# A Swin block on one core: the loop over the blocks of windows written out as a straight line

## The edit

`run_steps` writes out all steps from -3 to 130 on every engine. A `Block` no longer carries a loop counter, so each count, address and place in the bias tile is a constant of the program. The stages and their order are the same.

```diff
--- before.py
+++ after.py
@@ -35,39 +35,34 @@
 
 
 AHEAD, BEHIND = 3, 3
-UNROLL = 4
+RING = 4
 FIRST_STEP, LAST_STEP = -AHEAD, BLOCKS - 1 + BEHIND
-FULL_FIRST = BEHIND + 3
-FULL_STEPS = (BLOCKS - AHEAD - FULL_FIRST) // UNROLL * UNROLL
-FULL_END = FULL_FIRST + FULL_STEPS
 assert CH * 128 == INNER == MLP_DIM
 
 
 class Block:
 
 
-    def __init__(self, base, i=None):
-        self.base, self.i = base, i
+    def __init__(self, base):
+        self.base = base
 
     def __add__(self, n):
-        return Block(self.base + n, self.i)
+        return Block(self.base + n)
 
     def __sub__(self, n):
-        return Block(self.base - n, self.i)
+        return Block(self.base - n)
 
     def exists(self):
 
-        return self.i is not None or 0 <= self.base < BLOCKS
+        return 0 <= self.base < BLOCKS
 
     def is_block(self, number):
 
-        return self.i is None and self.base == number
+        return self.base == number
 
     def count(self, per_block, more=0):
 
-
-        c = per_block * self.base + more
-        return min(c, per_block * BLOCKS) if self.i is None else self.i * (per_block * UNROLL) + c
+        return min(per_block * self.base + more, per_block * BLOCKS)
 
     def ring(self, size):
 
@@ -75,23 +70,17 @@
 
     def rounds(self):
 
-        r = self.base // UNROLL
-        return r if self.i is None else self.i + r
+        return self.base // RING
 
 
 def some(count):
 
-    return not isinstance(count, int) or count > 0
+    return count > 0
 
 
 def run_steps(eng, step):
 
-    for s in range(FIRST_STEP, FULL_FIRST):
-        step(Block(s))
-    with eng.Fori(0, FULL_STEPS // UNROLL) as i:
-        for u in range(UNROLL):
-            step(Block(FULL_FIRST + u, i))
-    for s in range(FULL_END, LAST_STEP + 1):
+    for s in range(FIRST_STEP, LAST_STEP + 1):
         step(Block(s))
 
 
@@ -271,13 +260,13 @@
                 if some(n := (b - 4).count(PAIRS, PAIRS)):
                     eng.wait_ge(x1_ready, n)
                 eng.dma_start(x_in[:, b.ring(4)].rearrange("p a n -> p (a n)"),
-                              x[bass.ds(b.count(1), 1)].rearrange("a p n -> (a p) n")).then_inc(x_loaded[b.ring(4)], 16)
+                              x[b.base:b.base + 1].rearrange("a p n -> (a p) n")).then_inc(x_loaded[b.ring(4)], 16)
 
             @stage
             def store(b):
 
                 eng.wait_ge(result_ready, b.count(1, 1))
-                eng.dma_start(out[bass.ds(b.count(1), 1)].rearrange("a p n -> (a p) n"),
+                eng.dma_start(out[b.base:b.base + 1].rearrange("a p n -> (a p) n"),
                               x1[:, b.ring(4)].rearrange("p a n -> p (a n)")).then_inc(stored[b.ring(4)], 16)
 
             def step(s):
@@ -635,11 +624,8 @@
 
                 last_pair = ROWS if p == PAIRS - 1 else 0
                 flat = bias_sb[:, :, :, :, :].rearrange("p a b w j -> p (a b w j)")
-                if b.base % UNROLL != UNROLL - 1:
-                    at = last_pair
-                else:
-                    at = b.rounds() % 2 * (2 * ROWS) + last_pair
-                return flat[:, bass.ds(at, ROWS)]
+                at = last_pair + (2 * ROWS if b.base % NW == NW - 1 else 0)
+                return flat[:, at:at + ROWS]
 
             @stage
             def add_bias(b, p):
```

## The computation

```python
def window_attention(x):                       # 12 heads of 32
    x = roll(x, (-3, -3))
    q, k, v = split(x @ w_qkv, 3)              # cut into windows of 49 tokens
    dots = einsum('bhwid,bhwjd->bhwij', q, k) * 32 ** -0.5
    dots = dots + pos_emb[rel] + masks         # masks: last row and last column of windows
    out = einsum('bhwij,bhwjd->bhwid', softmax(dots), v)
    return roll(out @ w_out + b_out, (3, 3))

x = x + window_attention(ln(x, ln1_g, ln1_b))
x = x + gelu(ln(x, ln2_g, ln2_b) @ w_mlp1 + b_mlp1) @ w_mlp2 + b_mlp2
```

## Baseline

| | |
|---|---|
| time, median of 3 | 2954.39 us |
| the profiled execution, time / span | 2954.04 us / 2952.2 us |
| TensorE matmuls: busy, count | 2807.4 us (95%), 64394 |
| TensorE weight loads: busy, count | 2532.3 us (86%), 64394 |
| VectorE busy | 2192.7 us (74%) |
| ScalarE busy | 1940.9 us (66%) |
| GpSimd busy | 2103.3 us (71%) |
| chain that ended last | TensorE 94%, issue 4%, VectorE 1% |
| mean granted TensorE clock | 0.964 |

### Profiler output for the unedited kernel

The page is one execution under the profiler, slowest core; times in us unless marked ns, Lnnn a source line. Parts: engine busy times, 40 slices in busy tenths (PEclk is TensorE's granted clock), DMA queues, the critical chain, the costliest instruction groups (busy, mean ns, idle before and its releaser), DMA issues.

```text
span 2952.2 us, 154534 instructions
## 1 busy us (share of the span) xinstructions
PE 2807.4 (95%) x64394; PEld 2532.3 (86%) x64394; DVE 2192.7 (74%) x6028; ACT 1940.9 (66%) x4357; POOL 2103.3 (71%) x2059
## 2 busy tenths in 40 slices
PE   7999999999999999999999999999999999999997
PEld 5988888888888888888888898888988889888896
DVE  4887777777777777787777777777777778777785
ACT  3766666666667666676666676666666667666775
POOL 4777667777677666777777776766776677777774
PEclk9999999999999999999999999999999999999999
DMA  1000000000000000000000000000000000000000
GB/s 29 16 18 18 15 16 16 18 16 16 16 18 17 16 15 18 18 16 17 17 16 16 18 17 16 15 16 18 17 15 16 18 16 17 16 17 17 15 17 11
DMA packets 31662, 49.24 MB, mean 17 GB/s; under 512 B 5554, under 2 KB 30980, under 8 KB 31076
## 3 DMA queue, kind: packets, MB, share of 16 engines
q1 hardware_dynamic: 30740, 39.34, 4.5%
q10 hardware_dynamic: 336, 0.44, 0.1%
HBM read 20.51 MB, written 19.27 MB: 13 GB/s over the span
## 4 chain that ended last, share of the span: by engine, by line
PE 94%; issue 4%; DVE 1%; SPq 0%; ACT 0%; POOL 0%; DMA 0%; DVEq 0%; ACTq 0%
PE qk_ps L816 18%; PE pT_ps L927 13%; PE s_ps L913 13%; PE o_ps L945 11%; PE v_ps L816 10%; PE o_ps L958 10%; PE up_ps L894 10%; PE up_ps L816 8%; PE v_ps L866 1%; PE qk_ps L826 1%; SPq L249 0%; DMA x_in<-in_x 0%; SPq L261 0%; DVE gT L733 0%; POOL rstd L368 0%
## 5 line engine op out<-in xcount | busy, mean ns | idle before, releaser
L387 POOL TENSOR_TENSOR s_sb<-s_sb,s_max 113x588 f32<-113x588 f32 x512 | 601.4, 1175 | 358.6 <-DVE s_max L656 348.8
L394 POOL TENSOR_TENSOR probs<-s_sb,s_rec 113x588 f32<-113x588 f32 x512 | 602.5, 1177 | 153.8 <-DVE s_rec L669 140.7
L927 PE MATMUL pT_ps<-ident,probs 113*113 113x113 f32 x3072 | 519.3, 279 | 0.5 <-ACT pT L483 0.3
L483 ACT ACTIVATE pT<-pT_ps 113x294 f32<-113x294 f32 x1024 | 422.1, 412 | 137.1 <-PE pT_ps L927 134.8
L648 DVE TENSOR_TENSOR s_sb<-s_ps,bias_sb 113x588 f32<-113x588 f32 x512 | 392.2, 766 | 159.9 <-PE s_ps L913 158.0
L927 PEld LDWEIGHTS pT_ps<-ident,probs 113*113 113x113 f32 x3072 | 423.6, 181 | 31.1 <-ACT pT L483 0.6
L816 PE MATMUL qk_ps<-hT_lo,wqkv_hi 97*128 97x400 f32 x768 | 348.9, 454 | 99.2 <-issue 88.0
L913 PEld LDWEIGHTS s_ps<-k_sb,q_sb 32*49 32x49 f32 x24576 | 343.4, 123 | 106.9 <-issue 83.2
L457 ACT ACTIVATE q_sb<-qk_ps 128x400 f32<-128x400 f32 x384 | 194.8, 507 | 360.6 <-PE qk_ps L816 349.9
L913 PE MATMUL s_ps<-k_sb,q_sb 32*49 32x49 f32 x24576 | 411.2, 210 | 7.0 <-issue 6.8
L662 DVE TENSOR_REDUCE s_sum<-s_sb 113x12 f32<-113x588 f32 x512 | 388.1, 758 | 20.8 <-ACT s_sb L474 20.7
(11 more groups left out here) (74 smaller groups left out, 5615.4 us busy)
## 6 DMA issues: line engine op xcount, KB each, us to landing
x_in<-in_x SPq DMA_DIRECT2D x128, 147.0 KB
out<-x SPq DMA_DIRECT2D x128, 147.0 KB
wqkv_raw<-in_w_qkv ACTq DMA_DIRECT2D x1, 432.0 KB, 5.9
w_raw<-in_w_mlp SPq DMA_DIRECT2D x2, 144.0 KB
bias_sb<-in_mask SPq DMA_DIRECT2D x1, 173.0 KB
wout_sb<-in_w_out SPq DMA_DIRECT2D x1, 144.0 KB
pos_sb<-in_pos_emb SPq DMA_DIRECT2D x7, 1.3 KB
ident<-in_identity SPq DMA_DIRECT2D x1, 64.0 KB, 2.6
```

Source lines behind the costliest of these rows:

```text
L387: eng.tensor_tensor(at, at, s_max[:, p].unsqueeze(2).broadcast_to([SPAN, HEADS, TOK]), ALU.subtract).then_inc(shifted, 1)
L394: eng.tensor_tensor(probs[:, p].rearrange("q h w j -> q (h w) j")[:, :, 0:TOK], s_sb[:, p].rearrange("q b c (w j) -> q (b c w) j", w=2), s ...
L483: eng.activation(pT[:, p % 2, CH * half:CH * half + CH].rearrange("q c h i -> q (c h) i"), pT_ps[0:SPAN, 0:CH * 128].rearrange("q (c i) -> ...
L927: last = eng.transpose(pT_ps[0:SPAN, 128 * j:128 * j + SPAN], probs[:, p, CH * half + j].rearrange("q w j -> q (w j)")[:, 0:SPAN], ident[0 ...
```

## Timing with the edit

Change in run time: -7.3%.

The straight line takes 2738.15 us (median of 4 runs, 2736.70 to 2739.27) against 2954.43 us before: 216.3 us less. The ratio is 0.9268, with a 95% interval of 0.9252 to 0.9284.

A forecast was written before the change was run, and what follows sets the result against it. TensorE was taken to bound the kernel. Removing the jumps saves 91.1 - 83.8 = 7.3 us a turn, times 28 or 29, so 2954 - 209 = 2745 us, range 2715 to 2795.

The forecast's parts named there:

- TensorE sets the end, and no other engine takes over: Whole kernel: TensorE is on 94% of the last-ending chain; VectorE busy 82 us and GpSimd 77 us of 100 don't limit.
- The pauses are the jump's price: First q/k matmul of a turn: 28 waits, 88.0 us in all, because instructions at the top of the body aren't there yet.
- The small pauses: A second wait of TensorE once a turn, 13.6 us in all, also read as the price of the loop's jump.
- A block without jumps costs what the opening shows: Written-out first steps, 100 to 200 us: 2402 matmuls at clock 1.00, so four blocks take 83.8 us against 91.1 looped.
- the gain of 209 us: Whole loop: 7.3 us saved a turn, times 28 or 29, 204 to 212 us, taken off 2954 us.
- The lower case, 2720 us: Whole kernel: about 2720 us if no pause is left and every block runs like the written-out first steps.
- The low clock after the pause: Right after the pause, TensorE restarts at a lower clock: three matmuls take 1.36 us instead of 0.57.
- case of 2815 us: Only the large pause and slow matmuls after it go, 3.15 + about 1.8 us, 28 times: about 2815 us.
- The main sum: Four blocks: 91.1 us a loop turn minus 83.8 us written out, 7.3 us times 28 or 29, giving 2745 us.
- A straight line that starves for instructions: Whole straight line: each of 568 instruction packets costs TensorE 0.7 us, 398 us on 2745, about 3140 us; slower 0.03.

## Looking back

### Why the prediction was right, and where its sizes were off

**The main cause.** TensorE's jump back to the top of its loop, 28 times. The loop cost 108.6 us of idle time, most of it pauses of 3.1 us before the first matmul of a turn, and 106.5 us of longer busy time for the same matmuls, some 94 of them because TensorE ran at half clock for 3.4 to 10.2 us around the end of each pause. With the loop on TensorE alone the kernel took 2942.82 us (2941.74 with all loops, on that chip); with the loop on the four other engines alone, 2740.13 us.

**TensorE sets the end, and no other engine takes over.** Right. After the change TensorE is busy in 99% of the new span; in windows of 100 us VectorE is busy 82 us and GpSimd 78 to 80.

**The pauses are the jump's price, as the instructions at its target are missing.** Right for the large pauses. In the kernel before, a packet of instructions starts 0.14 to 0.82 us into each of the 28 pauses, and TensorE goes on 1.51 to 1.69 us after its landing. When the jump was announced ahead of time with nothing else changed, that packet started 0.62 to 0.75 us ahead of the pause where one over 1.5 us was left (11 times), the pauses before the q/k matmuls fell from 88.0 to 27.2 us and the kernel from 2941.74 to 2838.90 us. The small pauses, 13.6 us in all, were put down to the same jump, and there the reading fails in part: they belong to TensorE's loop and end after the landing of a packet as well, but they lie more than 60 us after the jump, so they aren't a wait for the top of the body. The loop's counter isn't the main cause: with 56 steps in the body, one jump, and registers still in 112 steps, the kernel took 2763.16 us, where a cost of registers would have kept about 2947; at most 18 us can be theirs. The Trainium skill (Advanced Engine Details and Errata, Control Flow Timing) prices a compare-and-branch at about 108 ns; 28 of these would be an estimated 3 us. The trace has 88.0 / 28 = 3.14 us for a pause at a taken jump of TensorE, and the measurement decides.

**A block without jumps costs what the opening shows.** Right, and this carried the sum: 83.8 us for four blocks were read from the first steps, which were written out before the change too, 83.4 us were measured in the middle of the straight line, and the gain of 209 us came out as 216. The lower case, 2720 us with every block at that pace, came without a sum; at that pace the kernel took 2738 us.

**The low clock after the pause.** Right in kind, mis-sized where the prediction put a number on it. Its case of 2815 us, in which only the large pauses and the slow matmuls after them go, counted about 1.8 us of slower matmuls a turn and shows the rows of one pause. The low stretch there was one of the shortest, 3.4 us; others lasted 6.8 and 10.2 us, and TensorE's busy time fell by 106.5 / 28 = 3.8 us a turn, some 94 / 28 = 3.4 of it by the clock. The main sum escaped the mistake because it compared whole turns with the opening. That the clock follows idle time and not the jump was shown in the straight line: 28 waits of 2.46 us, put in with no jump, made TensorE busy 73.1 us longer at the same matmuls and brought a low stretch 27 times. The Trainium skill (Advanced Engine Details and Errata, Clock Domains) says that the array's clock is gated to 1.2 GHz when idle; the 0.50 of the rows after these pauses agrees.

**A straight line that starves for instructions.** The way to a slower kernel, 3140 us, did not occur. After the change instructions came in 511 + 119 = 630 packets and 9.34 MB, against 568 + 18 = 586 and 9.46 MB before, and TensorE's one wait for issue of note is 1.2 us. Fetching straight on kept up; what cost most before was the change of place.

### What to carry to other kernels

When an engine that sets the end shows, at the same instruction once a turn, a pause in which it waits for nothing that the profile names, compare a whole turn with a stretch that is already written out: the pause alone doesn't show the slower matmuls after it, here half of the price. Only the loop of the engine at the limit was worth taking out; with the other four still looping the kernel took 2740 us, against 2738. Where TensorE must keep a loop, fewer turns (2763 us with 56 steps in the body) or a jump announced ahead (2839 us on a chip where the loop took 2942) bring back part of it.

### What the runs showed that was not expected

- Pauses of the same length need not have the same effect on TensorE's clock: after 28 pauses of 1.26 us it fell 5 times, after 28 of 2.46 us 27 times, after the 28 jumps with 3.1 us every time.
- The single jump in a body of 56 steps cost 10.7 us, more than one in the body of four (7.7 us). TensorE's own pause was 4.1 us instead of 3.1, it waited 1.3 us for GpSimd and VectorE, whose loops of four steps cost next to nothing, and two stretches at half clock followed instead of one. This was seen in one profiled execution.
- TensorE's small pauses once a turn, before a projection or a scores group and well away from the jump (13.6 and 6.8 us in all), vanish when TensorE alone is written out and stay when it alone loops. With one jump in 112 steps they are nearly gone too. They belong to its short loop and end 1.19 to 1.55 us after a packet of instructions has landed; why those packets come late in the loop and not in the straight line wasn't found.
